# Key and token transposes on TensorE through one PSUM bank, and instruction orders written out by hand

**Trace summary.** The page is one execution under the profiler, slowest core; times in us unless marked ns, Lnnn a source line. Parts: engine busy times, 40 slices in busy tenths (PEclk is TensorE's granted clock), DMA queues, the critical chain, the costliest instruction groups (busy, mean ns, idle before and its releaser), DMA issues.

```text
span 262.6 us, 4566 instructions; the slowest of 8 cores (260.2 to 262.6 us)
## 1 busy us (share of the span) xinstructions
PE 212.8 (81%) x1282; PEld 110.3 (42%) x1282; DVE 182.4 (69%) x380; ACT 127.4 (49%) x159; POOL 94.7 (36%) x189
## 2 busy tenths in 40 slices
PE   0006267397988989999999999999999999999492
PEld 0005243233454544445454544445445445444140
DVE  2558899277889888989888878684564745646431
ACT  2194765947678577765756565646153200200200
POOL 0383463334462725527071706234140120210320
PEclk9999995769999999999999999999999999999859
DMA  5899999989998998899955542706644040140321
GB/s 155 285 314 298 220 174 237 134 211 192 199 228 178 261 178 232 227 188 262 133 170 113 169 80 83 122 0 147 56 119 83 0 121 0 42 81 0 120 82 80
DMA packets 54376, 39.21 MB, mean 149 GB/s; under 512 B 47056, under 2 KB 47056, under 8 KB 54352
## 3 DMA queue, kind: packets, MB, share of 16 engines
q1 hardware_dynamic: 51264, 36.18, 59.7%
q0 software_dynamic: 2224, 2.64, 7.2%
q10 hardware_dynamic: 864, 0.11, 0.3%
HBM read 22.16 MB, written 8.39 MB: 116 GB/s over the span
## 4 chain that ended last, share of the span: by engine, by line
PE 57%; DVE 18%; issue 8%; DMA 7%; POOL 5%; ACT 2%; DVEq 1%; SPq 0%; POOLq 0%; ACTq 0%
PE psq L342 36%; PE psb L380 15%; DMA z2T<-z2tok 4%; DVE st L451 3%; DVE st L452 3%; DMA xo<-x 3%; DVE gm L499 2%; PE psb L395 2%; PE psf L364 2%; DVE cmax L460 2%; DVE hst L502 1%; DVE hst L503 1%; POOL lexp L277 1%; DVE gm L545 1%; ACT z2tok L660 1%
## 5 line engine op out<-in xcount | busy, mean ns | idle before, releaser
L342 PE MATMUL psq<-kT 128*128 128x512 bf16 (+3 forms) x640 | 129.8, 355 | 4.6 <-ACT kT L654 4.6
L342 PEld LDWEIGHTS psq<-kT 128*128 128x128 bf16 x640 | 53.5, 99 | 55.5 <-issue 8.9
L380 PE MATMUL psb<-wTb,z2T 128*128 128x512 bf16 x240 | 57.9, 397 | 1.9 <-DVE gm L545 1.9
L460 DVE TENSOR_REDUCE cmax<-psq 128x1 f32<-128x1024 f32 (+3 forms) x36 | 38.9, 1083 | 16.1 <-PE psq L342 9.6
L667 ACT ACTIVATE tgTb<-psm 128x128 bf16<-128x128 f32 x16 | 4.4, 272 | 69.5 <-PE psm L386 69.5
L380 PEld LDWEIGHTS psb<-wTb,z2T 128*128 128x128 bf16 x240 | 23.8, 102 | 30.6 <-issue 7.8
L277 POOL TENSOR_TENSOR lexp<-cE,lsub 128x8 f32<-128x8 f32 x16 | 26.4, 1651 | 21.9 <-DVE lsub L513 21.9
L650 ACT ACTIVATE ktok<-gm,inv 128x1024 bf16<-128x1024 f32 x13 | 14.9, 1148 | 30.3 <-POOL inv L258 30.3
L262 POOL TENSOR_TENSOR gx<-cE,gt 128x1 f32<-128x1 f32 x16 | 9.4, 590 | 44.0 <-DVE gt L486 44.0
L632 ACT ACTIVATE gm<-xm,nb,rs 128x1024 f32<-128x1024 f32 x16 | 19.6, 1227 | 9.9 <-POOL nb L251 9.9
L660 ACT ACTIVATE z2tok<-gm,hnb,hrs 128x1024 bf16<-128x1024 f32 x16 | 19.8, 1236 | 8.4 <-POOL hnb L270 8.4
(11 more groups left out here) (78 smaller groups left out, 232.9 us busy)
## 6 DMA issues: line engine op xcount, KB each, us to landing
xm<-x SPq DMA_DIRECT2D x16, 512.0 KB, 7.0
xo<-x SPq DMA_DIRECT2D x16, 512.0 KB, 6.4
y<-gm SPq DMA_DIRECT2D x16, 512.0 KB, 3.5
wTb<-wt POOLq DMA_DIRECT2D x1, 2048.0 KB, 35.7
kT<-ktok SPq DMA_TRANSPOSE x26, 3.3
ugb<-ug POOLq DMA_DIRECT2D x1, 272.0 KB, 20.7
vPb<-vp POOLq DMA_DIRECT2D x1, 256.0 KB, 36.2
z2T<-z2tok SPq DMA_TRANSPOSE x16, 4.7
```

Source lines behind the costliest of these rows:

```text
L342: mm = e.matmul(psq[n % 2][:, s, 0:w], kT[:, c, 128 * m:128 * m + 128], kT[:, c, 2048 * s + 512 * i:2048 * s + 512 * i + w], start=(c == 0 ...
L380: e.matmul(ps[:, o, :], z2T[:, m % 2, c, :], wTb[:, c, 512 * o:512 * o + 512], start=(c == 0), stop=False, skip_group_check=True)
L460: e.tensor_reduce(out, psq[n % 2][:, :, 0:w], axis=AX.XY, op=ALU.max).then_inc(q_red, 1)
```

**Old kernel.**

- time, median of 3 runs: 265.02 us (264.0 to 265.87)
- profiled execution, its own time: 264.64 us
- its span, slowest core (all cores): 262.6 us (260.2 to 262.6)
- granted TensorE clock, by core: 0.959 to 0.973
- busy PE / DVE / ACT / POOL: 212.8 / 182.4 / 127.4 / 94.7 us
- matmuls on PE: 1282

**Reference program.**

```python
z   = layernorm(x)
out = gelu(z);  k = out / |out|
sim = k @ k.T                                  # per sequence
s   = max over earlier tokens of sim           # first token: k . ema
f   = w * s + (1 - w) * (k . ema)
h   = x + out * (1 - alpha + alpha * exp(-tau * f))
z2  = layernorm(h)
g   = softmax(z2 @ gate_w.T)                   # 8 experts
lora = sum over e of g[e] * (z2 @ U[e].T) @ V[e].T   # rank 16
y   = h + z2 @ W.T + lora / 16
```

**Modification.**

1. All key transposes and all `z2` transposes are done by TensorE into one PSUM bank `ptr`; the transposing DMAs are gone. Who empties the bank and who scales the keys is given by tables, D for VectorE, A for ScalarE.
2. A step of the comparison is one side (s) of up to 512 columns in one of three banks, in place of both sides in two of four banks; the maxima are taken for each.
3. The gated rows are transposed into `psf` in place of `psm`.
4. Every engine's sequence is written out over all slots, in place of the rounds j.
5. Slot 15 is done in halves of 512 columns; the mean and variance of its `h` are computed from sums over gelu, x and their product taken earlier; two of its exponentials are by ScalarE.

```diff
+NORM = "DDDDDAAAAAADDADAAAADAADDDADAAADA"     # index 2p+s; before: 6 D, 26 A
+EVAC = "DAADDADDDADAAAADADAADAAADDDDAAADA"    # index 2p+s; before: 3 D, 3 A, 26 by DMA
+ZEVAC = "AAAAADADDDADADD"                     # before: by DMA
-    psq = [... nc.psum_tensor(f"psq{i}", [128, 2, 512], F32) for i in range(2)]
+    psq = ... nc.psum_tensor("psq", [128, 3, 512], F32)
+    ptr = ... nc.psum_tensor("ptr", [128, NCHUNK, 128], BF16)
...
-        def key_transpose(p, s):
-            e.dma_start(kT[:, :, col:col + 128], ktok[:, k, :], transpose=True).then_inc(d_kt[k], 16)
-        def z_transpose(m):
-            e.dma_start(z2T[:, m % 2, :, :], z2tok[:, m % 2, :], transpose=True).then_inc(d_zt[m % 2], 16)
...
+        def take_bank(evacuated):
+            if bank_user:
+                e.wait_ge(*bank_user[-1])
+            bank_user.append(evacuated)
         def key_transposes(p, s):
+            e.wait_ge(*normed(p, s))
+            take_bank(keys_in(p, s))
             for c in range(NCHUNK):
+                mm = e.transpose(ptr[:, c, :], ktok[:, 2 * (p % 2) + s, 128 * c:128 * c + 128], ident[:, :])
+        def z_transposes(m):
+            e.wait_ge(f_z, m + 1)
+            take_bank(z_in(m))
+            for c in range(NCHUNK):
+                mm = e.transpose(ptr[:, c, :], z2tok[:, m % 2, 128 * c:128 * c + 128], ident[:, :])
...
+        def similarity(m, i, s):
+            n, w = 2 * (QF[m] + i) + s, step_width(m, i)
+            if n >= 3:
+                e.wait_ge(q_red, n - 2)
             for c in range(NCHUNK):
+                mm = e.matmul(psq[:, n % 3, 0:w], kT[:, c, 128 * m:128 * m + 128],
+                              kT[:, c, 2048 * s + 512 * i:2048 * s + 512 * i + w], ...)
...
-        for j in range(LAST):      # PE
-            ...
+        ... similarity(8, 2, 0); similarity(8, 2, 1); base(4); key_transposes(10, 0); similarity(9, 0, 0)
...
+        similarity(15, 1, 1); similarity(15, 2, 0); similarity(15, 2, 1); similarity(15, 3, 0)
+        z_transposes(14); similarity(15, 3, 1); lora_gate(14); base(13); lora_out(13); base(14)
+        gated_transpose(14); z_half(0); z_half(1); lora_out(14); lora_gate(15); base_half(0)
+        base_half(1); gated_transpose(15); lora_half(0); lora_half(1)
...
+        def step_max(m, i, s):     # DVE
+            e.reduce_max(cmax[:, m, 2 * i + s:2 * i + s + 1], psq[:, n % 3, 0:w], axis=AX.X)
+        def z_evac(m):             # DVE; ScalarE has its own, with e.copy
+            e.tensor_copy(z2T[:, m % 2, :, :], ptr[:, :, :]).then_inc(f_zev["D"], 1)
+        def cross():
+            e.scalar_tensor_tensor(junk[:, 0, :], gm[:, NXM - 1, :], 1.0, xm[:, NXM - 1, :], ALU.bypass, ALU.mult,
+                                   accum_out=lxg[:, :]).then_inc(t_x, 1)
```

More of the change, by code:

```diff
@@ L37, in step_width, with turn @@
     return 512 if i < m // 4 else 128 * (m % 4 + 1)
-def dma_turns(p):
-    return sum(1 for q in range(NPE, p + 1) if q % 2 == p % 2)
+def turn(table, t):
+    return table[:t + 1].count(table[t])
 def build_program():
@@ L129, in build_program @@
     tgTb = sb("tgTb", [128, 2, 128], BF16)
-    psq = [ex.enter_context(nc.psum_tensor(f"psq{i}", [128, 2, 512], F32)) for i in range(2)]
+    lsg = sb("lsg", [128, 1], F32)
+    lmg = sb("lmg", [128, 1], F32)
+    lt = sb("lt", [128, 2], F32)
+    lvx = sb("lvx", [128, 1], F32)
+    lvg = sb("lvg", [128, 1], F32)
+    lxg = sb("lxg", [128, 1], F32)
+    lc = sb("lc", [128, 1], F32)
+    lc2 = sb("lc2", [128, 1], F32)
+    lq = sb("lq", [128, 1], F32)
+    psq = ex.enter_context(nc.psum_tensor("psq", [128, 3, 512], F32))
     psb = ex.enter_context(nc.psum_tensor("psb", [128, 2, 512], F32))
@@ L134, in build_program @@
     psf = ex.enter_context(nc.psum_tensor("psf", [128, 512], F32))
-    pst = [psb[:, i, :].bitcast(BF16).rearrange("p (c f) -> p c f", c=NCHUNK) for i in range(2)]
+    ptr = ex.enter_context(nc.psum_tensor("ptr", [128, NCHUNK, 128], BF16))
+    pzt = [ptr[:, 0:4, :], psq[:, 2, 0:256].bitcast(BF16).rearrange("p (c f) -> p c f", c=4)]
     d_xm = [sem(f"d_xm{i}") for i in range(NXM)]
@@ L170, in base_bank, with normed, keys_in, z_in @@
     def base_bank(m):
-        return psq[0] if m == NP - 2 else psb
+        return psq[:, 0:2, :] if m == NP - 2 else psb[:, :, :]
+    def normed(p, s):
+        return k_norm[NORM[2 * p + s]], turn(NORM, 2 * p + s)
+    def keys_in(p, s):
+        return k_evac[EVAC[2 * p + s]], turn(EVAC, 2 * p + s)
+    def z_in(m):
+        return f_zev[ZEVAC[m]], turn(ZEVAC, m)
     def sp_program(e):
@@ L201, in sp_program, with store_half @@
[L201 to L217, removed]
+        def store_half(o):
+            e.wait_ge(t_add, o + 1)
+            e.dma_start(yd[128 * NP - 128:128 * NP, 512 * o:512 * o + 512],
+                        gm[:, NXM - 1, 512 * o:512 * o + 512]).then_inc(d_y[NXM - 1], 16)
@@ new lines, in sp_program @@
+        load_own(0); load_other(0); load_own(1); load_other(1); constants_in(); load_own(2)
+        load_other(2); load_own(3); load_other(3); load_own(4); load_other(4); load_own(5)
+        load_other(5); load_own(6); load_other(6); load_own(7); load_other(7); store(0); load_own(8)
+        load_other(8); store(1); load_own(9); load_other(9); load_own(10); store(2); load_other(10)
+        load_own(11); load_other(11); store(3); load_own(12); load_other(12); load_own(13)
+        load_other(13); load_own(14); store(4); load_other(14); load_own(15); load_other(15); store(5)
@@ L218, in sp_program @@
+        store(6); store(7); store(8); store(9); store(10); store(11); store(12); store(13); store(14)
+        store_half(0); store_half(1)
         for i in range(NXM):
-            e.wait_ge(d_y[i], 32)
+            e.wait_ge(d_y[i], 48 if i == NXM - 1 else 32)
     def pool_program(e):
[L223 to L226, removed]
         def constants():
@@ L241, in weights, with var1, rstd1, shift1 @@
             e.dma_start(vPb[:, :], vpd).then_inc(d_vp, 16)
-        def rstd(p):
+        def var1(p, s):
+            e.wait_ge(k_mv, 2 * p + s + 1)
+            e.tensor_tensor(ve[:, p, s:s + 1], mv[:, p, s, 1:2], ceps[:, 0:1], ALU.add).then_inc(k_ve, 1)
+        def rstd1(p, s):
+            e.wait_ge(k_ve, 2 * p + s + 1)
+            e.tensor_tensor(rs[:, p, s:s + 1], ve[:, p, s:s + 1], cmh[:, 0:1], ALU.pow).then_inc(k_rs, 1)
+        def shift1(p, s):
+            e.wait_ge(k_rs, 2 * p + s + 1)
+            e.tensor_scalar(nb[:, p, s:s + 1], mv[:, p, s, 0:1], rs[:, p, s:s + 1], -1.0,
+                            ALU.mult, ALU.mult).then_inc(k_nb, 1)
+        def floor1(p, s):
+            e.wait_ge(k_sq, 2 * p + s + 1)
+            e.tensor_scalar(sm[:, p, s:s + 1], ss[:, p, s:s + 1], 1e-24, None, ALU.max).then_inc(k_sm, 1)
+        def inverse1(p, s):
+            e.wait_ge(k_sm, 2 * p + s + 1)
+            e.tensor_tensor(inv[:, p, s:s + 1], sm[:, p, s:s + 1], cmh[:, 0:1], ALU.pow).then_inc(k_inv, 1)
+        def var(p):
             e.wait_ge(k_mv, 2 * p + 2)
             e.tensor_tensor(ve[:, p, :].unsqueeze(2), mv[:, p, :, 1:2], ceps[:, :].unsqueeze(2),
[L246 to L249, removed]
+                            ALU.add).then_inc(k_ve, 2)
+        def rstd(p):
+            e.wait_ge(k_ve, 2 * p + 2)
+            e.tensor_tensor(rs[:, p, :], ve[:, p, :], cmh[:, :], ALU.pow).then_inc(k_rs, 2)
+        def shift(p):
+            e.wait_ge(k_rs, 2 * p + 2)
             for s in range(2):
@@ new lines, in lines @@
+        def lines():
+            e.wait_ge(t_x, 1)
+            e.wait_ge(k_sq, 2 * NP - 1)
+            e.tensor_scalar(lmg[:, :], lsg[:, :], 1.0 / D, None, ALU.mult).then_inc(t_ln, 1)
+            e.wait_ge(t_ln, 1)
+            e.tensor_scalar(lt[:, 0:1], lmg[:, :], lmg[:, :], -1.0, ALU.mult, ALU.mult).then_inc(t_ln, 1)
+            e.tensor_scalar(lt[:, 1:2], lmg[:, :], mv[:, NP - 1, 0, 0:1], -1.0, ALU.mult, ALU.mult).then_inc(t_ln, 1)
+            e.tensor_tensor(lvx[:, :], mv[:, NP - 1, 0, 1:2], ceps[:, 0:1], ALU.add).then_inc(t_ln, 1)
+            e.wait_ge(t_ln, 3)
+            e.tensor_scalar(lvg[:, :], ss[:, NP - 1, 0:1], 1.0 / D, lt[:, 0:1], ALU.mult, ALU.add).then_inc(t_ln, 1)
+            e.tensor_scalar(lc[:, :], lxg[:, :], 1.0 / D, lt[:, 1:2], ALU.mult, ALU.add).then_inc(t_ln, 1)
+            e.wait_ge(t_ln, 6)
+            e.tensor_scalar(lc2[:, :], lc[:, :], 2.0, None, ALU.mult).then_inc(t_ln, 1)
@@ new lines, in pool_program @@
+        e.memset(ceps[:, :], EPS).then_inc(c_pool, 1)
+        e.memset(cmh[:, :], -0.5).then_inc(c_pool, 1)
+        e.memset(cE[:, :], E_CONST).then_inc(c_pool, 1)
+        e.wait_ge(c_pool, 3)
+        constants(); var1(0, 0); ema_norm(); rstd1(0, 0); shift1(0, 0); weights(); var1(0, 1)
+        floor1(0, 0); rstd1(0, 1); var1(1, 0); inverse1(0, 0); shift1(0, 1); rstd1(1, 0); var1(1, 1)
+        shift1(1, 0); rstd1(1, 1); shift1(1, 1); var1(2, 0); rstd1(2, 0); shift1(2, 0); floor1(0, 1)
+        var1(2, 1); inverse1(0, 1); rstd1(2, 1); shift1(2, 1); floor1(1, 0); inverse1(1, 0); var(3)
```

(153 more changed lines are left out.)

404 lines of the change are left out of this document (202 added, 202 removed).

**Forecast.** Before about 106 us PE was taken as starved, mostly by VectorE and full DMA queues; from there to the last comparison PE itself was the bound. 265 + 20 - 10 - 3.5 - 20 gave about 252 us, range 243 to 264.

**Effect.** New time over old: 0.9846, so faster.

The changed kernel takes 261.12 us (260.52 to 261.59, 4 runs) against 265.43 us before (264.0 to 265.87, 4 runs): ratio 0.9846, 95% interval 0.9801 to 0.989. That is 1.5% faster, 4.3 us. The forecast was 252 us. Only undisturbed runs are compared: of one kernel of the experiments, the one with slot 15 whole, two of four runs (273.1 and 302.9 us) are left out, because cores of one die showed a lower granted clock in them.

The account below looks back on a forecast made before the run.

Parts of the forecast that it names:

- PE's added work, 20 us: 42 more sets of eight transposes on PE, most in its saturated part, were estimated to add 20 us.
- Front, 20 us back: Before about 106 us: no transposes waiting in full DMA queues, sooner loads and a smaller clock dip give back 20 us.
- Base 13 leaves the saturated part, 3.5 us: Base 13's 3.5 us of PE work were to move from the saturated part into the wait for slot 15's gate.
- Tail, 10 us less: After the last comparison: 25 us become 15, as bases 13 and 14 fill slot 15's gate wait and statistics cost no pass.
- Sum: Whole kernel: 265 + 20 - 10 - 3.5 - 20, about 252 us.
- The other side, about 268 us: VectorE's 207 us bounds the first half, sets wait for the bank; front gives only 5 us. Slower by over 1%: 0.11.

**Why the prediction was right in direction and wrong in size.**

The measured outcome, 261.1 against 265.4 us, is a small rest of two large effects that nearly cancel, and of a shorter tail. The loss: 41 more sets of eight transposes at 0.45 us are 18.5 us of PE work, and PE is the limit from about 52 us to the last comparison. Putting only the keys of pairs 8 to 15 back on DMA took 255.9 us, 5.3 less. The gain in front: transposes on PE instead of DMA ended the starvation of PE, which is full from about 52 us and not from 107, and gave back 15.4 us. Putting all transposes back on DMA, with the new orders kept, took 268.2 us, though a part of its loss is its own DMA queue. So the last comparison ends 3.1 us later than before, and the tail behind it is 6.7 us shorter: 3.6 us net on spans, 4.3 in time. With slot 15 alone put back whole the kernel took 263.9 us beside 264.5 before: the halves and the statistics from sums are nearly all of the gain.

The forecast can be held against one mark, the end of the last comparison on PE, 237.5 us before and 240.6 us after. Base 0 to 12 lie ahead of it in both kernels.

- **PE's added work, 20 us.** Right. It is 41 x 0.45 = 18.5 us up to the mark. That it is really paid was shown where 16 sets went back to DMA in the second half: PE's busy time and the kernel's both fell by 5 us.
- **Front, 20 us back.** Right in mechanism, too large. The mark moved by 3.1 us with 18.5 us of work added, so 15.4 us came back. Of these, 9.2 are idle time of PE (40.5 us up to the mark before, 31.3 after) and 6.2 are work that takes less time; the first base took 5.73 us before, at a mean clock of 0.63, and 3.62 after, at 1.00. Some 2 us of the 15.4 belong to the orders and to who scales the keys, since they stayed with the transposes back on DMA. The term was a guess over "some 25 us" that PE loses between its first comparison and 106 us; by the trace PE is idle for 18.3 us there, and only the slow clock and the late start can make up the rest. What is left is mostly the start: PE waits 11.0 us for the first scaled keys after the change, and 14.8 us before. With VectorE relieved of 12.5 us, by statistics over fewer columns, only 1.3 us were gained, so that engine's time is not the main part of the rest.
- **Base 13 leaves the saturated part, 3.5 us.** False, and wrong in kind: it brought 0 us. Base 13 started at 237.36 us in the kernel before, right behind the last comparison: it was in the tail already. That order stood in the round loop (all comparisons of round j, then base j-2) and could have been read there.
- **Tail, 10 us less, because bases 13 and 14 now fill the wait for slot 15's gate and its statistics cost no pass.** Right in sign, a third too large: 25.1 us became 18.4, 6.7 less. The first reason is false like the term above: both bases filled that wait before as well, at 237.4 and 242.0 us. The second held. With slot 15 put back whole the tail was 22.2 us, so the halves and the statistics from sums account for 3.8 us. The other 2.9 go with a gate that is ready 0.9 us sooner (a maximum over 512 columns in place of 1024, and an exponential by ScalarE), with transposes and a copy in place of the last DMA, and with the order of the last small products; they were not told apart. What limits the tail now is PE, which works on bases 13 and 14 until 248.4 us, while slot 15's z2 is ready for its transposes at 247.4.
- **Sum.** The misses are 4.6 + 3.5 + 3.3 - 1.5 = 9.9 us. On spans the forecast was -13.5 us and the outcome -3.6.
- **The other side, about 268 us: VectorE with 207 us bounds the first half, and every set waits for the bank.** Not what happened, though not far off. VectorE was the largest part of the chain in front before, about 40 of 106 us, but not most of it. Its work grew as forecast, by 25 us summed over its instructions, but its busy time came to 194.6 us; from 50 to 140 us it is busy for 85 us of 90 and waits about 4 us, yet PE is full there and VectorE's relief alone brought 1.3 us. But it stands behind PE, together with ScalarE's copies: with seven of eight transposes left out PE's work fell by 11.5 us and the time by 6.9 only, and with VectorE relieved too by 9.6.

What stays open: what holds the kernel after PE's and VectorE's work are both cut. The chain of that run goes through a load that SyncE's order puts behind a store, and through ScalarE's copies; neither was tested. Nor was the new order tested with well placed DMA transposes in front.

The TensorE page of the Trainium skill ("TensorE: Matmul & The Clock Gate", section "Wait — 56ns, not 53.3ns?") gives 55 to 56 ns from one 128-column bf16 matmul to the next at full clock. The trace agrees: eight transposes take 0.45 us.

**What to carry to other kernels.**

Where a move pays depends on which engine is short at that time: transposes on PE paid while PE was starved and DMA full, and cost about their own length once PE was full and DMA idle. The mixed form, keys of pairs 8 to 15 by DMA and the rest on PE, took 255.9 us against 261.1 for PE throughout and 268.2 for DMA throughout; whether pair 8 is the best place to switch was not tried. Before counting work as moved out of a full stretch, look up in the timeline where it stands now: two terms of this forecast moved bases that were already there. And when a limit is lifted, ask how close the next engine is: here 11.5 us off PE were worth 6.9.

**What the runs showed of the hardware.**

- A transpose on PE is recorded with about 0.22 us, but eight in a row take 0.45 us; one alone between other matmuls took 0.06 to 0.15 us. Leaving out seven of eight saves less than seven eighths.
- The granted clock was low where PE was starved: between 45 and 60 us it was 0.72 before, 1.00 after, and 0.66 with the DMA transposes put back. A wait of 1.22 us near the end, with short work around it, went with a last base of 4.91 us in place of 3.62.
- A statistics pass of 512 columns took 0.676 us and one of 256 columns 0.409 us: halving it saves 0.267 us, not half.
- A DMA transpose of 128x1024 bf16 took 3.1 us from issue to landing at its fastest. While the loads of x filled the DMA queues one took 8.58 us and, in the run with all transposes back on DMA, 9.78 us.
